# Audio tower on one core: scores copied to SBUF by ScalarE, selection steps interleaved on VectorE, value products of three steps in column groups

**Trace summary.** How to read it: one execution, slowest core, us unless ns; L and a number is a source line. 1 busy time by engine, 2 the same in 40 slices (tenths; PEclk the granted TensorE clock), 3 DMA queues, 4 the chain that set the end, 5 groups by cost and what they waited for, 6 DMA issues and landing times. The chain is left out here.

```text
span 1477.9 us, 38087 instructions
## 1 busy us (share of the span) xinstructions
PE 1328.1 (90%) x12162; PEld 1125.1 (76%) x12162; DVE 1202.1 (81%) x1999; ACT 1006.6 (68%) x2105; POOL 327.3 (22%) x1045
## 2 busy tenths in 40 slices
PE   6954799999999899999999899999999899999996
PEld 4643588777887788777887788777887788777775
DVE  1122788998889888998889888998889888999994
ACT  1144477777777677777777677777777777776664
POOL 1003111242114211241114211241114211241111
PEclk9977799999999999999999999999999999999998
DMA  2000000010001100010001100010001100010000
GB/s 77 30 0 33 24 12 16 18 50 27 12 18 48 31 12 15 18 50 29 10 17 49 30 14 13 18 50 28 11 18 48 31 15 13 18 50 28 17 18 11
DMA packets 36802, 37.87 MB, mean 26 GB/s; under 512 B 5048, under 2 KB 36472, under 8 KB 36600
## 3 DMA queue, kind: packets, MB, share of 16 engines
q1 hardware_dynamic: 36600, 35.31, 7.7%
HBM read 22.80 MB, written 12.49 MB: 24 GB/s over the span
## 5 line engine op out<-in xcount | busy, mean ns | idle before, releaser
L554 PE MATMUL pair<-v_aug,wT 128*128 (+1 forms) x4608 | 589.7, 278 | 0.9 <-ACT o_raw L848 0.4
L554 PEld LDWEIGHTS pair<-v_aug,wT 128*128 128x128 f32 x4608 | 553.5, 193 | 19.5 <-ACT qf L809 1.5
L554 PE MATMUL pair<-stack 98*128 98x128 bf16 (+1 forms) x3072 | 478.5, 246 | 97.0 <-ACT wT L841 50.9
L554 PEld LDWEIGHTS pair<-stack 98*128 98x128 bf16 (+1 forms) x3072 | 285.6, 98 | 220.4 <-issue 151.0
L962 DVE MAX8 top_a<-pair 128x8 f32<-128x746 f32 x384 | 356.6, 929 | 67.6 <-PE pair L554 54.0
L980 DVE MAX8 top_b<-rest 128x8 f32<-128x746 f32 x384 | 358.9, 935 | 25.3 <-issue 1.6
L973 DVE MATCH_REPLACE8 rest<-top_a,pair 128x746 f32<-128x746 f32 x384 | 355.3, 925 | 0.3 <-issue 0.3
L832 ACT ACTIVATE pen<-pair,top_b 128x746 bf16<-128x746 f32 x384 | 338.9, 883 | 19.8 <-DVE top_b L980 9.9
L841 ACT ACTIVATE wT<-pair 128x768 f32<-128x768 f32 x384 | 309.7, 807 | 1.0 <-PE pair L554 1.0
L554 PE MATMUL pair<-neg_big,pen 128*128 128x128 bf16 x2304 | 309.6, 220 | 0.0
L823 ACT ACTIVATE stack<-pair 2x128 bf16<-2x128 f32 x384 | 103.3, 269 | 286.4 <-PE pair L554 267.9
(11 more groups left out here) (110 smaller groups left out, 1045.9 us busy)
## 6 DMA issues: line engine op xcount, KB each, us to landing
qk_parts<-parts SPq DMA_DIRECT2D x48, 192.0 KB, 1.9
stack<-qk_parts SPq DMA_DIRECT2D x128, 72.0 KB
stack<-qk_parts SPq DMA_DIRECT2D x128, 48.0 KB
stack<-qk_parts SPq DMA_DIRECT2D x128, 24.0 KB
x_sb<-in_x_dram SPq DMA_DIRECT2D x8, 375.0 KB
out_dram<-res SPq DMA_DIRECT2D x8, 320.0 KB
out_dram<-res SPq DMA_DIRECT2D x8, 53.0 KB
W_rows<-in_L_tok_W_dram SPq DMA_DIRECT2D x1, 320.0 KB, 3.0
```

What stands on the lines that cost most here:

```text
L554: return nc.tensor.matmul(o, lhsT=l, rhs=r, start=start, stop=stop, skip_group_check=True)
```

**Old kernel.**

| | before |
|---|---|
| time, median of 3 | 1479.88 us (1479.62 to 1482.47) |
| span of the profiled execution | 1477.9 us |
| TensorE matmul busy | 1328.1 us (90%) |
| VectorE busy | 1202.1 us (81%) |
| ScalarE busy | 1006.6 us (68%) |
| GpSimd busy | 327.3 us (22%) |

**Computes.**

```
x: (8, 750, 128) f32                             # 8 batches
h = tok(x)        # 5 taps x 128 -> 128, relu, batch norm over all frames: (8, 746, 128)
h = h + softmax((n@Wq+bq) * s @ (n@Wk+bk).T) @ n             # n = layernorm(h)
y = layernorm(h); y = y + depthwise_conv3(y) + pos_b
q, k, v = split(y @ qkv_w.T + qkv_b)             # 8 heads of 16
idx  = top_k(q*s @ k.T, 16)                      # per query and head, of 746 keys
attn = softmax(the 16 selected scores)
out  = h + (attn @ v[idx]).heads_joined @ wo_w.T + wo_b
```

**Patch.** Scores go to one PSUM pair, and ScalarE copies each score tile to one of four SBUF buffers; VectorE and the penalty read the copy. VectorE takes, in one period, the first MAX8 of step j-1, the second MAX8 of step j-2 and the MATCH_REPLACE8 of step j-1. Later stages move one period further back. `wT` holds three steps; every third period, 18 products with 32 columns of values as the stationary operand and `wT` as the moving one write three 32-row strips of one PSUM tile, which ScalarE copies as one; four transposing jobs a batch bring the heads' outputs back to rows. The values are held for one batch in place of all. One period is added.

```diff
-FIRST, LAST_PERIOD = 8, 56
+FIRST, LAST_PERIOD = 9, 57
...
+END = {(48, "F"): "o_rows0", (48, "G"): "o_rows1", (50, "F"): "o_rows2", (52, "G"): "o_rows3",
+       (54, "F"): "o_cols0", (54, "G"): "o_cols1", (55, "F"): "out0", (55, "G"): "out1"}
+GROUP = 3
+LANE = 32
+VALUES_AT = 4
+COPIES = 4
...
-        v_aug = sb("v_aug", [P, B, NT, HEADS, DA])
+        v_aug = sb("v_aug", [P, NT, VW])
...
         top_b = sb("top_b", [P, 2, 8])
-        rest = sb("rest", [P, 2, H2])
+        sc = sb("sc", [P, COPIES, N])
+        rest = sb("rest", [P, 2, N])
         shift = sb("shift", [P, 2, RQ + 2], BF16)
         pen = sb("pen", [P, 2, NP], BF16)
-        wT = sb("wT", [P, 2, 2, 3 * P])
-        o_raw = sb("o_raw", [P, B, NT, HEADS * DA])
+        wT = sb("wT", [P, 2, NT, GROUP, P])
+        o_heads = sb("o_heads", [GROUP * LANE, GPH, HEADS, P])
+        o_raw = sb("o_raw", [P, NT, HEADS * DA])
...
+        scores_ps, masked_ps, jobs_ps = pair[0], pair[1], pair[2]
+        heads_ps, row_ps = pair[3][:, 0, 0:P], pair[3][:, 1, 0:P]
...
+            def values(fb):
+
+                copied(pool, front_no(fb, "v1"))
+                nc.gpsimd.tensor_tensor(v_aug[:, :, 0:HEADS * DA].rearrange("p t (h d) -> p t h d", d=DA)[:, :, :, 0:D],
+                                        v_rows[:].rearrange("p t (h d) -> p t h d", d=D),
+                                        vb_row[:].rearrange("p (h d) -> p h d", d=D).unsqueeze(1).broadcast_to(
+                                            [P, NT, HEADS, D]), ALU.add).then_inc(s_v, 1)
...
+                elif kind == "o_rows":
+                    h0, g = 4 * (half // GPH), half % GPH
+                    pe.wait_ge(s_o, (TPB // GROUP) * fb + GPH * (h0 + 3) + g + 1)
+                    for m in range(4):
+                        last = nc.tensor.transpose(bank[:, GROUP * LANE * m:GROUP * LANE * (m + 1)],
+                                                   o_heads[:, g, h0 + m, :], ident[0:GROUP * LANE, 0:GROUP * LANE])
...
-                    if not (isinstance(b, int) and b == 0 and i < 2):
-                        pe.wait_ge(s_pen, n - 1)
+                    if not (isinstance(b, int) and b == 0 and i < 1):
+                        pe.wait_ge(s_copied, n)
                     for f in range(2):
-                        last = mm(pair[s][:, f, 0:H2], stack[0:RQ, u, 0, P * (i % NT):P * (i % NT + 1)],
+                        last = mm(scores_ps[:, f, 0:H2], stack[0:RQ, u, 0, P * (i % NT):P * (i % NT + 1)],
                                   stack[0:RQ, u, 1, H2 * f:H2 * (f + 1)])
                     last.then_inc(s_sc, 1)
...
-                i, n = steps(b, j, 2)
+                i, n = steps(b, j, 3)
...
-                        o = pair[2][:, f, :]
+                        o = masked_ps[:, f, :]
...
-                i, n = steps(b, j, 1)
+                i, n = steps(b, j, 2)
                 if i is not None:
                     pe.wait_ge(s_shift, n + 1)
-                    pe.wait_ge(s_rest, n + 1)
-                    mm(pair[i % 2][0:RQ + 2, 0, 3 * P:4 * P], shift[:, i % 2, :], ident_bf[:]).then_inc(s_row, 1)
+                    if not (isinstance(b, int) and b == 0 and i < 1):
+                        pe.wait_ge(s_rowc, n)
+                    mm(row_ps[0:RQ + 2, :], shift[:, i % 2, :], ident_bf[:]).then_inc(s_row, 1)
                 job(b, j, "F", front)
                 job(b, j, "G", front)
-                i, n = steps(b, j, 3)
-                if i is not None:
-                    s, u = i % 2, (i // NT) % 2
-                    if i % TPB == 0:
-                        pe.wait_ge(s_v, NT * (b + i // TPB + 1))
-                    pe.wait_ge(s_wT, n + 1)
-                    if not (isinstance(b, int) and b == 0 and i < 1):
+                i, n = groups(b, j, 4)
+                if i is not None:
+                    h = (i // NT) % HEADS
+                    if i % TPB == GROUP - 1:
+                        pe.wait_ge(s_v, b + i // TPB + 1)
+                    pe.wait_ge(s_wT, b * TPB + i + 1)
+                    if not (isinstance(b, int) and b == 0 and i < GROUP):
                         pe.wait_ge(s_o, n)
-                    name, _, number = job_at(b, j - 1, "G", front_before(b, j, front))
-                    if name is not None:
-                        copied(pe, number)
-                    first = values_from((i // NT) % HEADS)
                     for k in range(NT):
-                        last = mm(obank, wT[:, s, k // 3, P * (k % 3):P * (k % 3 + 1)], 
-                                  v_aug[:, b + i // TPB, k, :, :].rearrange("p h d -> p (h d)")[:, first:first + P],
-                                  k == 0, k == NT - 1)
+                        for m in range(GROUP):
+                            last = mm(heads_ps[LANE * m:LANE * (m + 1), :],
+                                      v_aug[:, k, DA * h:DA * h + LANE],
+                                      wT[:, (i // GROUP) % 2, k, m, :], k == 0, k == NT - 1)
                     last.then_inc(s_pv, 1)
...
             def period(b, j, front):
-                i, n = steps(b, j, 2)
-                if i is not None:
-                    act.wait_ge(s_row, n + 1)
-                    nc.scalar.activation(stack[RQ:RQ + 2, (i // NT) % 2, 0, P * (i % NT):P * (i % NT + 1)],
-                                         pair[i % 2][RQ:RQ + 2, 0, 3 * P:4 * P], ACT.Copy).then_inc(s_rowc, 1)
-
-                i, n = steps(b, j, 2)
-                if i is not None:
-                    s = i % 2
-                    act.wait_ge(s_tb, n + 1)
-                    if not (isinstance(b, int) and b == 0 and i < 2):
-                        act.wait_ge(s_st, n - 1)
-                    nc.scalar.activation(halves(pen[:, s, 0:N]), pair[s][:, :, 0:H2], ACT.Relu,
-                                         bias=top_b[:, s, 7:8], scale=-1.0).then_inc(s_pen, 1)
+                i, n = steps(b, j, 0)
+                if i is not None:
+                    act.wait_ge(s_sc, n + 1)
+                    if not (isinstance(b, int) and b == 0 and i < COPIES):
+                        act.wait_ge(s_pen, n - COPIES + 1)
+                    nc.scalar.activation(halves(sc[:, i % COPIES, :]), scores_ps[:, :, 0:H2], ACT.Copy
+                                         ).then_inc(s_copied, 1)
+
                 copy_out(b, j - 1, "F", front_before(b, j, front))
+                copy_out(b, j - 1, "G", front_before(b, j, front))
+
                 i, n = steps(b, j, 3)
                 if i is not None:
                     act.wait_ge(s_st, n + 1)
-                    if not (isinstance(b, int) and b == 0 and i < 2):
-                        act.wait_ge(s_pv, n - 1)
-                    nc.scalar.activation(wT[:, i % 2], pair[2][:, :, 0:3 * P], ACT.Exp).then_inc(s_wT, 1)
-
-                i, n = steps(b, j, 4)
-                if i is not None:
-                    h = (i // NT) % HEADS
-                    at = 3 * P + DA * h - values_from(h)
+                    if i % GROUP == 0 and not (isinstance(b, int) and b == 0 and i < 2 * GROUP):
+                        act.wait_ge(s_pv, b * (TPB // GROUP) + i // GROUP - 1)
+                    nc.scalar.activation(wT[:, (i // GROUP) % 2, :, i % GROUP, :].rearrange("p (f k) q -> p f k q", f=2),
+                                         masked_ps[:, :, 0:3 * P].rearrange("p f (k q) -> p f k q", q=P),
+                                         ACT.Exp).then_inc(s_wT, 1)
+
+                i, n = groups(b, j, 5)
+                if i is not None:
                     act.wait_ge(s_pv, n + 1)
-                    nc.scalar.activation(o_raw[:, b + i // TPB, i % NT, DA * h:DA * (h + 1)],
-                                         pair[3][:, 1, at:at + DA], ACT.Copy).then_inc(s_o, 1)
-                copy_out(b, j - 1, "G", front_before(b, j, front))
+                    nc.scalar.activation(o_heads[:, (i // GROUP) % GPH, (i // NT) % HEADS, :],
+                                         heads_ps[0:GROUP * LANE, :], ACT.Copy).then_inc(s_o, 1)
...
+                i, n = steps(b, j, 2)
+                if i is not None:
+                    act.wait_ge(s_row, n + 1)
+                    nc.scalar.activation(stack[RQ:RQ + 2, (i // NT) % 2, 0, P * (i % NT):P * (i % NT + 1)],
+                                         row_ps[RQ:RQ + 2, :], ACT.Copy).then_inc(s_rowc, 1)
+                i, n = steps(b, j, 2)
+                if i is not None:
+                    s = i % 2
+                    act.wait_ge(s_tb, n + 1)
+                    if not (isinstance(b, int) and b == 0 and i < 2):
+                        act.wait_ge(s_st, n - 1)
+                    nc.scalar.activation(pen[:, s, 0:N], sc[:, i % COPIES, :], ACT.Relu,
+                                         bias=top_b[:, s, 7:8], scale=-1.0).then_inc(s_pen, 1)
...
             def period(b, j, front):
+                def started(i, count):
+                    return not (isinstance(b, int) and b == 0 and i < count)
+
```

(43 more changed lines are left out.)

**Predicted.** TensorE bounded the step before (3.41 us), ScalarE would after (3.2 us), step 3.26: 0.15 us less for some 390 steps, 58 us, about 6 us back, giving 1428 us, range 1392 to 1470.

**After the run.** Run time went up by 15.7%.

The changed kernel takes 1714.58 us (1711.08 to 1717.31) against 1481.18 us, a ratio of 1.157 (1.155 to 1.159). The prediction had been 1428 us, faster.

What follows compares the result with a forecast made beforehand.

Steps and rivals of the forecast that it cites:

- TensorE bounds the step, so a third of its value products is a gain.: Steady stage: TensorE, busy 3.19 of 3.41 us a step, bounds it; value products fall from 1.54 to 0.51 us, allowed 0.65.
- the 4% that was forecast: Steady step: 3.26 us in place of 3.41, 0.15 us less for some 390 steps, 58 us.
- The block of value products would cost about 0.65 us a step.: TensorE's value products in three column groups: a third of 1.54 us would be 0.51; 0.65 us a step allowed.
- the feared failure to overlap: Rival: column groups don't overlap, ScalarE and VectorE stand 1.4 us 128 times, 180 us, about 1600 us; slower had 0.10.
- the forecast 2.3: TensorE's busy time a step after the change: falls to about 2.3 us and leaves the path.
- ScalarE comes to 3.2 us a step.: ScalarE gains the score copy, counted at 0.75 us, saves little on output copies, and becomes the bound at 3.2 us.
- Engines in order lose a little, 0.06 us.: Engines running in order and taking turns at being longest lose a little: step 3.26 us over ScalarE's 3.2.
- VectorE stays at 3.0 to 3.05 us.: VectorE keeps three passes of 925 to 935 ns, from different steps without mutual waits: 3.0 to 3.05 us a step.
- Six us for the end.: The extra period and the added transposes at the end give back about 6 us in all.

**Why the prediction was wrong.**

The kernel was forecast to take 1428 us and took 1714.6, against 1481.2 before. The main cause: the work that was taken off TensorE was hardly on the cycle that sets a step, so taking it away gained next to nothing, while the emptier TensorE got a lower clock, and the new batch end and the score copy on ScalarE added time. With the value products in column groups (and the transposes and moved jobs that belong to them) but no score copy, the kernel took 1610.7 us against 1479.8, 131 of the 233 us lost. When TensorE was given constant work in the place of the value products, that kernel took 1536.2 us: 74 us of the 131 went with the clock, and the rest lies at the batch's end. The score copy and the orders that came with it make the other 104 us.

- *TensorE bounds the step, so a third of its value products is a gain.* This step failed first. TensorE was busy 3.19 of 3.41 us, but a step went round ScalarE's row copy, penalty and exponential, then TensorE's masked scores and row, and back: 2.98 us in a light period (one without a front job on TensorE) before, and 2.98 us in one with no value products at all. They had filled TensorE's wait during ScalarE's two us. In periods with front jobs too, where the clock was full, the steps with column groups came to 90.7 us for 27 places of the batch against 91.7 before: a gain of about 1%, not the 4% that was forecast. Busy share had been read as the bound. (The step before is 322 distances in 1099.9 us, 3.42; the forecast's 1100.1 us is a slip that changes nothing.)
- *The block of value products would cost about 0.65 us a step.* The number was right by luck: 243.8 us over 384 steps is 0.63. At full clock 36 instructions in three column groups took 1.51 us, 0.50 a step, the third that three groups side by side would give; the lower clock, of which nothing had been said, brought the mean to 0.63. On the whole array 12 instructions had taken 1.55 us, so the groups do run side by side and the feared failure to overlap did not happen. The Trainium skill, TensorE: Matmul & The Clock Gate, Part 3, gives 2.38x for three groups with 512 moving columns; with the 128 columns of this kernel it was 3.1x at full clock, and the measurement decides here.
- *Nothing was said of the clock.* This term stood at nothing. The granted clock had been 0.99 to 1.00 in the steady stage and was now 0.83 to 0.87 in stretches of 200 us, with pieces at 1.2 in place of 2.4 GHz after TensorE's waits. The same block of value products took 1.51 us at one level and, in the 16 blocks of the changed kernel that lay wholly in the other, 2.78 us. The lower clock lengthened other work too (the same scores and masked scores took 554.7 us in place of 478.5), and TensorE was busy 2.96 us a step, not the forecast 2.3. Giving TensorE constant work brought the clock to 0.97: 54 us came back in the changed kernel with six matmuls a period put ahead of the masked scores, 74 us in the kernel with column groups and no score copy, where all places but the batch's end then took nearly what they took before (136.4 and 135.2 us a batch). The Trainium skill, TensorE: Matmul & The Clock Gate, Part 1, says that "the default state is throttled, and activity releases the throttle"; the two runs agree.
- *ScalarE comes to 3.2 us a step.* Mis-sized: 3.38. The copy's 0.79 us hid almost nothing, and the penalty, now read from SBUF, took 918 ns where it had taken 883. A pass of about the copy's length added to the kernel before, waiting for nothing, cost 49 us, so the load alone isn't likely to be the 104 us that separate the changed kernel from the one without the copy.
- *Engines in order lose a little, 0.06 us.* This step failed too: ScalarE was idle for 0.70 us of each 4.08. Its period now begins with a copy of scores made in the same period, and there is one PSUM pair of scores, so TensorE can't run ahead; the next scores stood behind TensorE's jobs and value products. With the next scores issued ahead of those, the kernel took 1653.2 us, 61 less; half of the wait moved on to the exponential. Two other orders only moved or added waits: with ScalarE's penalty ahead of its exponential the kernel took 1745.7 us, with TensorE's jobs and value products ahead of the masked scores 2205.6. A second PSUM pair for the scores beside the copy was not tried.
- *VectorE stays at 3.0 to 3.05 us.* Right, 2.98; the second MAX8 and the MATCH_REPLACE8 now followed without a gap (0.1 us of idle time ahead of them in all, where it had been 25.6), which was worth nothing, as it was not the bound.
- *Six us for the end.* Far too little, because it was counted once and stands in every batch: the eight periods at a batch's end took 41.7 us in place of 30.7. Here is a piece of the changed kernel's chain of waits there, where the normalising of the heads' outputs follows a layer norm's power on GpSimd and TensorE waits for it (1.2 us at a batch's end, so a small part of the eleven):

```profile
944.71 1.35 POOL ln_pow L502
...
946.30 1.50 POOL o_n L561
947.80 0.14 issue
947.93 1.51 PE pair L626 x6
949.45 3.45 PE pair L580 x38
...
952.92 0.04 ACT sc L857
```

With column groups, no score copy and the clock restored, these periods still cost 7.1 us a batch more than before, which makes about the whole remaining 54 us. Which of the added transposes and copies, the front jobs moved to later periods and the new waits does it was not tried. The split of the other 104 us between the copy's length (61 us came off with half of it) and its tie to the same period's scores (61 us came off with the scores earlier) also stays open: the two overlap, as 61 and 61 make more than 104.

**What to carry to other kernels.**

An engine that is busy 94% of the time can still be filling somebody else's wait: before relieving it, follow one step round its cycle in a light stretch and see whether the work to be removed is a link of that cycle or stands beside it. If it stands beside it, as here, its removal gains next to nothing, and on TensorE it can cost the clock. And before an engine's stream gets a new first instruction that needs something made in the same period, ask what else stands ahead of its producer in the other engine's stream.

**What I had not expected of the hardware.**

Adding work made kernels faster twice: 3072 fp32 instructions that nobody reads took 74 us off, 2304 bf16 ones 54 us. The clock fell although TensorE had no long rest, only waits such as the 1.27 us in the timeline of the column groups, and a few up to 3.6 us; with the places of the value products filled it stood at 0.98 in the steady stage. Three column groups with different moving operands cost no more than one product on the whole array: 36 instructions in 1.51 us.
